# A two-part graph network: corner products of two tiles on alternating rows, movement layers moved into a graph product, rings of four, and a last stage that adds halves

**Trace summary.** How to read it: one execution, slowest core, us unless ns; L and a number is a source line. 1 busy time by engine, 2 the same in 40 slices (tenths; PEclk the granted TensorE clock), 3 DMA queues, 4 the chain that set the end, 5 groups by cost and what they waited for, 6 DMA issues and landing times. The chain is left out here.

```text
span 22952.9 us, 278702 instructions
## 1 busy us (share of the span) xinstructions
PE 12668.7 (55%) x63839; PEld 11397.1 (50%) x63840; DVE 13586.0 (59%) x35582; ACT 2154.9 (9%) x5199; POOL 15978.7 (70%) x16546
## 2 busy tenths in 40 slices
PE   2222766677755655666633333335556699983332
PEld 2222666677754444666533333335555696443332
DVE  8887777677767776444422222224666554238888
ACT  0000111111111110000100000001222122210000
POOL 5776777577767777777377767774777677736665
PEclk7666666555568886555555555555555555555555
DMA  5001200011111111111100020002111213668777
GB/s 187 3 3 41 82 15 15 12 41 41 41 43 51 52 52 42 39 39 39 16 13 13 13 15 13 13 13 17 30 29 29 28 28 88 190 199 243 234 235 206
DMA packets 905954, 1436.39 MB, mean 63 GB/s; under 512 B 415170, under 2 KB 604057, under 8 KB 879758
## 3 DMA queue, kind: packets, MB, share of 16 engines
q0 software_dynamic: 608256, 803.77, 15.0%
q1 hardware_dynamic: 297511, 630.68, 8.9%
HBM read 854.70 MB, written 586.40 MB: 63 GB/s over the span
## 5 line engine op out<-in xcount | busy, mean ns | idle before, releaser
L1762 POOL DMA_INDIRECT sum_rows<-corners,cells x1664 | 1573.0, 945 | 1035.4 <-issue 480.7
L909 POOL DMA_INDIRECT cheb11p_rows<-table,cheb11p_at x1664 | 1574.0, 946 | 863.0 <-issue 476.2
L1726 POOL DMA_INDIRECT cell_s<-hold x1664 | 1656.0, 995 | 643.1 <-issue 548.7
L2098 POOL DMA_INDIRECT cells<-toc_pay,toc_at x1664 | 1638.0, 984 | 663.7 <-issue 518.9
L827 POOL DMA_INDIRECT rec_d<-wide,recs x1664 | 1634.2, 982 | 552.4 <-issue 524.8
L2271 POOL DMA_INDIRECT msgs<-msg_out,msg_at x1632 | 1598.4, 979 | 590.8 <-issue 516.0
L909 POOL DMA_INDIRECT cheb02p_rows<-table,cheb02p_at x1664 | 1574.0, 946 | 588.2 <-issue 510.9
L909 POOL DMA_INDIRECT cheb12p_rows<-table,cheb12p_at x1664 | 1574.0, 946 | 584.6 <-issue 476.7
L1275 POOL DMA_INDIRECT att_rows<-table_fst,att_at x1664 | 1581.8, 951 | 513.4 <-issue 509.5
L599 POOL DMA_INDIRECT rec_s<-scats_rec,scats_at x1568 | 1556.0, 992 | 522.4 <-issue 496.5
L1839 PE MATMUL sum_sums<-acc 128*125 128x32 f32 x3328 | 737.2, 396 | 1620.9 <-issue 1100.8
(11 more groups left out here) (446 smaller groups left out, 33162.3 us busy)
## 6 DMA issues: line engine op xcount, KB each, us to landing
corners<-wide SPq DMA_DIRECT2D x200, 1050.0 KB
cells<-fill_fill SPq DMA_DIRECT2D x96, 578.0 KB
msg_pay<-cells SPq DMA_DIRECT2D x204, 272.0 KB, 2.7
msgs<-fill_fill SPq DMA_DIRECT2D x208, 256.0 KB
cheb02p_msg_rows<-msgs SPq DMA_DIRECT2D x208, 256.0 KB, 2.7
rec_d<-fill_fill SPq DMA_DIRECT2D x104, 304.0 KB
toc_raw<-rec_d SPq DMA_DIRECT2D x104, 304.0 KB, 2.9
fse<-att_rows SPq DMA_DIRECT2D x208, 144.0 KB, 1.7
```

The source lines that it names most:

```text
L909: pool.indirect_dma_start(rows[b][:, c, :], None, table[:, :], bass.IndirectOffsetOnAxis(ap=at[b][:, c:c + 1], axis=0)).then_inc(got[b], 16)
L1726: pool.indirect_dma_start(table[:, :], bass.IndirectOffsetOnAxis(ap=rows(j), axis=0), cells(j), None, bounds_check=P * NC - 1, oob_is_err= ...
L1762: pool.indirect_dma_start(rows[b][:, c, 0:W], None, corners[:, :], bass.IndirectOffsetOnAxis(ap=cells[:, j, 0:1].bitcast(I32), axis=0)).th ...
L2098: pool.indirect_dma_start(cells[:, :], bass.IndirectOffsetOnAxis(ap=at[b][:, c:c + 1], axis=0), pay[b][:, c, :], None, bounds_check=P * NC ...
```

**Starting point.**

| what | value |
| --- | --- |
| measured, median of 3 runs | 22,964.27 us (22,964.25 to 22,979.11) |
| profiled execution, its own time | 22,954.59 us |
| its span | 22,952.9 us |
| PE busy | 12,668.7 us (55%) |
| DVE busy | 13,586.0 us (59%) |
| ACT busy | 2,154.9 us (9%) |
| POOL busy | 15,978.7 us (70%) |
| mean granted clock of TensorE | 0.566 |
| three largest groups of indirect DMAs issued by POOL | 1,664 each, 945 to 995 ns each |

**Computes.**

```python
h = relu(layernorm(x))
# part 0: two Chebyshev layers, then attention (GATv2)
prop(h) = norm * segment_sum((h * norm)[src], dst)
X1 = -re * prop(X0) + X0 * (re - 1)
X2 = -2 * re * prop(X1) + X1 * 2 * (re - 1) - X0
h  = relu([X0, X1, X2] @ W.T + b)                 # run twice with the same W
x  = x + attention(h)
# part 1: spline convolutions, 5**3 kernels, 8 corners of a cell per edge
z = einsum("ni,kio->nko", x, W)                   # every kernel for every node
out[row] += sum_s basis[e, s] * z[col, idx[e, s]] # then / deg + b
h = elu(spline_conv(ones, stn1)); h = elu(spline_conv(h, stn2))   # 64 features
h = elu(h @ stn3_w + stn3_b);     t = h @ stn4_w + stn4_b         # "movement"
pseudo = clip(edge_attr + t[col] - t[row], 0, 1)
x = x + spline_conv(relu(layernorm(x)), new pseudo, conv_w)
```

**Change tried.** There are five parts.

- `corner_table` takes two node tiles at a time. Their products alternate, tile by tile, on different 32-row parts of TensorE, each tile having two PSUM banks of its own. VectorE empties the even tile's banks and ScalarE the odd tile's, bank by bank.
- The two elu steps, stn3 and stn4 leave their phases. They are cut into parts of four tiles that are woven into cheb11p, one slot in every six groups (`Movement`).
- `propagate` has four row buffers in place of two, and its indices are read in place, without ScalarE's copy. GpSimd's loop is unrolled.
- `spline_sums` writes one half of the eight weighed corners to PSUM and the other half to SBUF, and five additions take the place of one reduction.
- The first Chebyshev order and its table's store are done half way through the second spline layer's messages (`cell_messages`).

```diff
@@ propagate @@
+        rows = [ph.sb(f"rows{b}", [P, GRP, D]) for b in range(DEEP)]
...
+                for n in range(groups):
+                    b = n % DEEP
+                    if n >= DEEP:
+                        pool.wait_ge(mm_done, n - DEEP + 1)
                         pool.sem_inc(started, 1)
-                        if not first:
-                            pool.wait_ge(mm_done, 2 * t + b - 1)
-                            pool.sem_inc(started, 1)
-                        for c in range(GRP):
...
+                if move:
+                    for n in range(groups):
+                        group(n, n % DEEP)
+                        if n in slot_at:
+                            move.vector(dve, slot_at[n])
+                else:
+                    for b in range(DEEP):
+                        group(b, b)
+                    with dve.Fori(1, groups // DEEP) as t:
+                        for b in range(DEEP):
+                            group(DEEP * t + b, b)
+                add(groups - 1, 1)
                 if src:
...
+                    for n in range(groups):
+                        product(n // DEEP, n % DEEP)
+                        if n in slot_at:
+                            move.turn(pe, slot_at[n])
+                        if n - 2 in slot_at:
+                            move.product(pe, slot_at[n - 2])
...
+class Movement:
...
+    def vector(self, dve, s):
+        nc, shape = self.nc, [LO, self.T, HID]
+        steps = Steps(dve, self.steps_s, self.count)
+        if self.real(s - 4):
+            m = s - 4
+            dve.wait_ge(self.made[1], m + 1)
+            nc.vector.tensor_tensor(self.to[:, m * self.T:(m + 1) * self.T, :], self.py[1][:, :, :],
+                                    bc(self.b4, 1, [LO, self.T, 3]), ALU.add).then_inc(self.taken[1], 1)
+        for k, back in ((1, 3), (0, 1)):
+            if k == 0 and self.real(s - 2):
+                m = s - 2
+                y = self.part(m)
+                dve.wait_ge(self.made[0], m + 1)
+                nc.vector.tensor_tensor(y, self.py[0][:, :, :], bc(self.b3, 1, shape), ALU.add).then_inc(
+                    self.taken[0], 1)
+                dve.wait_ge(self.taken[0], m + 1)
+                nc.vector.tensor_scalar(self.low[1][:, :, :], y, 0.0, None, ALU.min).then_inc(self.low_ready[1], 1)
+            if self.real(s - back):
+                m = s - back
+                y, low = self.part(m), self.low[k][:, :, :]
+                dve.wait_ge(self.exped[k], m + 1)
+                steps(nc.vector.tensor_scalar(low, low, 1.0, None, ALU.subtract))
+                nc.vector.scalar_tensor_tensor(out=y, in0=y, scalar=0.0, in1=low, op0=ALU.max,
+                                               op1=ALU.add).then_inc(self.x_ready[k], 1)
+                dve.wait_ge(self.x_ready[k], m + 1)
+        if self.real(s):
+            y = self.part(s)
+            steps(nc.vector.tensor_tensor(y, y, bc(self.g.rdeg[:, s * self.T:(s + 1) * self.T], 2, shape), ALU.mult))
+            steps(nc.vector.tensor_tensor(y, y, bc(self.b2, 1, shape), ALU.add))
+            nc.vector.tensor_scalar(self.low[0][:, :, :], y, 0.0, None, ALU.min).then_inc(self.low_ready[0], 1)
+        self.count += steps.n
+
+    def scalar(self, act, s):
+        for k, back, keep in ((1, 2, 3), (0, 0, 1)):
+            if self.real(s - back):
+                act.wait_ge(self.low_ready[k], s - back + 1)
+                low = self.low[k][:, :, :]
+                self.nc.scalar.activation(low, low, ACT.Exp).then_inc(self.exped[k], 1)
+            if self.real(s - keep):
+                m = s - keep
+                act.wait_ge(self.turned[k], m + 1)
+                wait(act, self.made[k], m)
+                self.nc.scalar.copy(self.xt[k][:, :, :], self.pt[k][:, :, :]).then_inc(self.kept[k], 1)
+
+    def turn(self, pe, s):
+        for k, back in ((1, 3), (0, 1)):
+            if self.real(s - back):
+                m = s - back
+                pe.wait_ge(self.x_ready[k], m + 1)
+                wait(pe, self.kept[k], m)
+                for c in range(self.T):
+                    last = self.nc.tensor.transpose(self.pt[k][:, c, :], self.y[:, m * self.T + c, :],
+                                                    self.g.ident[0:LO, 0:LO])
+                last.then_inc(self.turned[k], 1)
...
@@ corner_table @@
+            nc.tensor.transpose(pt, h[:, q * QUAD * F:(q + 1) * QUAD * F], g.ident[0:LO, 0:LO]).then_inc(turned, 1)
+
         pe.wait_ge(normed, 1)
-        for t in range(NT):
-            if t % QUAD == 0:
-                nc.tensor.transpose(pt, h[:, t * F:(t + QUAD) * F], g.ident[0:LO, 0:LO]).then_inc(turned, 1)
-                pe.wait_ge(kept, t // QUAD + 1)
-            rows = slice(t % QUAD * F, (t % QUAD + 1) * F)
+        turn(0)
+        for p in range(NT // 2):
+            q = 2 * p // QUAD
+            pe.wait_ge(kept, q + 1)
+            if p % 2 == 1 and q + 1 < NT // QUAD:
+                turn(q + 1)
             for a in range(KS):
-                n = KS * t + a
-                if n >= 2:
-                    old_t, old_a = divmod(n - 2, KS)
-                    wait(pe, dve_out, 3 * old_t + until(dve_slabs, old_a))
-                    wait(pe, act_out, 3 * old_t + until(act_slabs, old_a))
+                n = KS * p + a
                 for k, (lo, hi) in enumerate(spans):
-                    last = nc.tensor.matmul(banks[n % 2][k][:, 0:(hi - lo) * F],
-                                            hT[t // QUAD % 2][rows, :],
-                                            w[rows, (a * SQ + lo) * F:(a * SQ + hi) * F], start=True, stop=True)
-                last.then_inc(made, 1)
-
-    def slab(copy, engine, out, t, k, a, half, r, first):
-        at = 2 * t + half
-        if first:
-            wait(engine, stored[at % len(ring)], 32 * (at // len(ring)))
-        engine.wait_ge(made, KS * t + a + 1)
-        for i, (lo, hi) in enumerate(spans):
-            last = copy(ring[at % len(ring)][:, lo:hi, r, :], pz[(KS * t + a) % 2][i][:, :, :])
-        last.then_inc(out, 1)
+                    for s in range(2):
+                        wait(pe, emptied[s], 2 * n - 1 + k)
+                    for s in range(2):
+                        rows = slice((2 * p + s) % QUAD * F, ((2 * p + s) % QUAD + 1) * F)
+                        nc.tensor.matmul(banks[s][k][:, 0:(hi - lo) * F], hT[q % 2][rows, :],
+                                         w[rows, (a * SQ + lo) * F:(a * SQ + hi) * F],
+                                         start=True, stop=True).then_inc(made[s], 1)
+
+    def empty(copy, engine, p, s):
+
+        def move(a, k, half, r):
+            lo, hi = spans[k]
+            return copy(ring[2 * half + s][:, lo:hi, r, :],
+                        banks[s][k][:, 0:(hi - lo) * F].rearrange("p (c f) -> p c f", f=F))
+
+        def plain(a, half, r):
+            for k in range(2):
+                engine.wait_ge(made[s], 2 * (KS * p + a) + k + 1)
+                move(a, k, half, r).then_inc(emptied[s], 1)
+
+        wait(engine, stored[s], 32 * p)
+        plain(0, 0, 0)
+        plain(1, 0, 1)
+        engine.wait_ge(made[s], 2 * (KS * p + 2) + 1)
+        move(2, 0, 0, 2)
+        engine.wait_ge(made[s], 2 * (KS * p + 2) + 2)
+        move(2, 1, 0, 2).then_inc(first_full[s], 1)
+        wait(engine, stored[2 + s], 32 * p)
+        for k in range(2):
+            move(2, k, 1, 0).then_inc(emptied[s], 1)
+        plain(3, 1, 1)
+        plain(4, 1, 2)
 
     @block.vector
     def _(dve):
-        for t in range(NT):
-            for k, (a, half, r) in enumerate(dve_slabs):
-                slab(nc.vector.tensor_copy, dve, dve_out, t, k, a, half, r, k in (0, 2))
+        for p in range(NT // 2):
+            empty(nc.vector.tensor_copy, dve, p, 0)
 
     @block.scalar
     def _(act):
-        for t in range(NT):
-            if t % QUAD == 0:
-                act.wait_ge(turned, t // QUAD + 1)
-                nc.scalar.copy(hT[t // QUAD % 2][:, :], pt).then_inc(kept, 1)
-            for k, (a, half, r) in enumerate(act_slabs):
-                slab(nc.scalar.copy, act, act_out, t, k, a, half, r, k in (0, 1))
+        def keep(q):
+            act.wait_ge(turned, q + 1)
+            nc.scalar.copy(hT[q % 2][:, :], pt).then_inc(kept, 1)
+
+        keep(0)
+        for p in range(NT // 2):
+            if p % 2 == 1 and 2 * p // QUAD + 1 < NT // QUAD:
+                keep(2 * p // QUAD + 1)
+            empty(nc.scalar.copy, act, p, 1)
...
@@ spline_sums @@
-        prod = ph.sb("prod", [P, GRP, 8, F])
+        upper = ph.sb("upper", [P, GRP, 4, F])
...
+        lower = ph.ps("lower", [P, GRP, 4, F])
...
-                                prod[:, c, 4 * k:4 * k + 4, :].rearrange("p (c s) f -> p c s f", s=2),
+                                (lower, upper)[k][:, c, :, :].rearrange("p (c s) f -> p c s f", s=2),
                                 pair, bc(weights[:, b * GRP + c, k, :, :], 3, [P, 2, 2, F]), ALU.mult)
```

(189 more changed lines are left out.)

53 lines of the change are left out of this document (25 added, 28 removed).

**Effect.** Change in run time: -3.3%.

The changed kernel takes 22,200.2 us (median of 4 runs, 22,197.26 to 22,216.75), against 22,964.26 us before on the same chip. That is a ratio of 0.9669 (95% interval 0.9657 to 0.9681), or 764 us less. The profiled execution has a span of 22,215.0 us, 737.9 us less than that of before.

A forecast was written before the change was run, and what follows sets the result against it. GpSimd was taken to bound most stages, TensorE the corner table and VectorE the last stage. Terms of -280, -165, -190, -50 and -20 us summed to -705, so about 22,260 us, range 22,130 to 22,460 eight times in ten.

The forecast's parts named there:

- Corner table: Corner table: matmuls on different rows overlap, the table ends before the cell scatters, which then set the end; about -280 us.
- Last stage: Last stage: five additions of 2.64 us replace VectorE's 3.59 us reduction, 0.8 us in each of 208 groups; -165 us.
- Movement: Gap ahead of cheb11p: all but the linear layer's part is movement, which fits into VectorE's idle time in cheb11p; -190 us.
- Rings of four: Three graph products: rings take part of the 63 and 64 us waits for TensorE and index copies; -50 us.
- First order done early: First Chebyshev order, done early: claimed to be worth -20 us.
- strongest way to a slower kernel: Corner table products don't overlap, +400 us, and woven movement stalls cheb11p by what it removed; about 23,200 us.

**Why the prediction was right, and which terms were off.**

The direction and the size held: 22,260 us was forecast with a range of 22,130 to 22,460, and 22,200 us was measured, 764 us less than before where 705 was forecast. Four causes make up the 738 us between the two profiled executions: the corner table 264, the last stage 202, the movement layers 184 and the deeper rings 89 us, read from the stages; the rest nearly cancels out. GpSimd, which issues one indirect DMA per 1.25 us, is the reason that each of them counts: in each place something had made it wait.

- **Corner table, -280 us forecast, -264 measured (the largest cause).** I took the table to be bound by TensorE, expected matmuls of two tiles on different 32-row parts to overlap, and the scatters of the cell records to set the end instead. These three steps held. In the trace two such matmuls start 0.01 us apart and last 0.84 to 0.90 us each. With both tiles put on the same rows, nothing else changed but the odd tiles' values, the table took 1,382 us in place of 944 (1,280 in the kernel before), and the kernel about 354 us more. The wait ahead of the last stage fell by 289.4 us; the scatters before it got 25.6 us longer, which I had not counted. Only part of that can be the table's denser stores: with the slow table of that run the scatters still took 2,220.9 us, against 2,229.3 in the changed kernel and 2,203.7 before. The rest stays open. The Trainium skill, "TensorE: Matmul & The Clock Gate", Part 3 on packing small matmuls, says that matmuls on distinct row groups run concurrently, with starts about 4 ns apart. The trace agrees that they overlap; their starts lie 6 to 40 ns apart here. The trace of the kernel before holds such a pair already, where one tile follows another (0.06 us apart).
- **Last stage, -165 us forecast, -202 measured.** The cause was right: VectorE's reduction over the corners set the pace, and five additions hand it to GpSimd. With the reduction put back alone the kernel took about 207 us more. The term was too small because I added the listed durations of five additions (2.64 us) and 0.15 us for waits, though most start before the one ahead is booked as ended: they took 2.54 us, and VectorE saved 1.05 us per group, not 0.8. That brought the group from 11.03 us (2,294.4 over 208) to 10.06 us, close to GpSimd's own 10.0, and only 23.0 us of GpSimd's waits for VectorE are left of 241.6. I had also not asked what the half in PSUM is for. With both halves in SBUF the kernel took about 48 us more and the stage 52 us more, with VectorE's additions no slower and GpSimd's gathers at 985 ns in place of 947.
- **Movement, -190 us forecast, -184 measured.** The gap ahead of the second Chebyshev layer's first product fell from 321.1 to 137.4 us. With the movement back in phases of its own it was 341 us, 20 more than in the kernel before, and the kernel took about 191 us more. Of the 20 us, 14 belong to the deeper rings, as told next. The woven steps cost that product some 7 us by the two traces.
- **Rings of four (four row buffers in place of two), -50 us forecast, -89 measured in the stages, some -80 by the run without them.** This term was undersized. I counted only the waits put down to TensorE and to the index copy; the waits put down to "issue" also held hiccups of up to 3.0 us, and all of them went: the three products got 49.0, 30.4 and 33.9 us shorter and run at GpSimd's issue rate. Some 12 us are given back in each of the two gaps behind the last two products. Another 14 us are given back behind the first, and hide in the movement's figure: with two buffers that gap was 123.4 us, with four 137.4. I had credited the index copy with a part. With two buffers and the indices still read in place the kernel took about 80 us more, and the products were as long as before, so beside two buffers the copy was worth nothing.
- **First order done early, -20 us forecast, about -10 in its own stages.** This step was wrong. The gap ahead of cheb02p did shrink, from 30.9 to 9.9 us (start to start), but the stage of the messages got 11.1 us longer (2,125.2 in place of 2,114.1 us from first to last scatter). I had put at nothing what VectorE's work does to GpSimd there: three scatters that GpSimd issued during the 12.5 us of that work lasted 5.12, 4.02 and 3.21 us, where the median is 0.98 us, and that is 9.4 of the 11.1 us. Up to cheb02p's first gather the two traces differ by only 2.8 us in place of 10 because the messages' first scatter already came 7.1 us later (6,821.0 in place of 6,813.9), ahead of anything that this part changes; in the five kernels of the experiments it came between 6,816.7 and 6,825.9. This is read from the traces alone; no run put that part back.

The forecast's strongest way to a slower kernel was that the two tiles' products don't overlap, priced at 400 us above the kernel before. With both tiles on the same rows they didn't, and the price was far too high: the table took 1,382 us against 1,280 before, and the wait ahead of the last stage 75 us more than before (388.4 against 313.1). The other half of that way, a woven movement that stalls its product, cost some 7 us. That kernel still took 407 us less than the kernel before (22,577.6 and 22,984.5 on one chip), since the other terms stand.

**What to carry to other kernels.**

Where one engine issues at a fixed rate through most of a kernel, price a change by the waits of that engine that it removes, and stop the sum where that engine's own rate takes over: here at 1.25 us per indirect DMA. Look for work with contraction over few rows that TensorE bounds, and let consecutive matmuls use different rows, with PSUM banks of their own; then check what comes next, here the stores. Where VectorE adds large tiles beside indirect DMAs of GpSimd, let one operand lie in PSUM, and look in the trace for long DMAs under each long VectorE instruction, as not every one with two SBUF operands does harm. Don't count work of VectorE as hidden because GpSimd sets the pace: it can hold up GpSimd itself.

**What the runs showed of the hardware.**

- An addition of VectorE with both operands in SBUF can hold up GpSimd's indirect DMAs. In the last stage their mean rose from 947 to 985 ns (1,664 of them, 62 us) with both halves in SBUF, while the additions took the same time. In the changed kernel itself a multiplication of 3,200 elements with both operands in SBUF (3.49 us) and the two instructions behind it left scatters of 5.12 and 4.02 us, the median being 0.98. The single reduction, with one SBUF operand, left the gathers at 948 ns in the run that put it back. The Trainium skill, "SBUF — State Buffer", section "SBUF: two separate sides", says that a VectorE instruction with two SBUF inputs and a GpSimd instruction that reads SBUF exclude each other for a whole instruction. The trace agrees for these, with a gather of 1.36 us that starts under such an addition, but not for the comparison of 1.20 us with two SBUF operands, both read with repeated elements: gathers that start under it last 945 to 947 ns. There the measurement decides, and the cause is open.
- Two matmuls of 384 or 416 columns of float32 on different 32-row parts, at a granted clock of 0.50 (1.2 GHz), overlap at almost their own time: the means are 0.84 and 0.93 to 0.94 us, against 0.84 and 0.91 in the kernel before. With the pairs overlapped the table's stores became its limit: ScalarE waited 240.4 us in the table for slabs to be stored, and TensorE 227.2 us for ScalarE, at a DMA share of 0.85 and 256 GB/s. The table's end came 82 us before that of the scatters (19,942 and 20,024), so a table slower by that much should have cost nothing, though no run tried it.
- A deeper ring moves waits as well as removing them: with four row buffers the three products got 128 us shorter than with two, and the gaps behind them 37 us longer. The last two products each end on a stretch in which transfers are slow (a DMA share near 0.9 at about 10 GB/s in the kernel before), and what GpSimd no longer waits for there is probably what it waits for in the gap.
